# Two PSUM banks for the decays and two for the copies of C, made a step ahead, in a Mamba scan

## The diff under test

The three decay banks become two, and the bank gained becomes a second one for the copies of C. With two decay banks every `next_decay` makes the decay one scan earlier in the count than before, and still waits for the same scan. The copy for the even state of step k+1 is now always made in step k, and waits for the weighing before the last one.

```diff
@@ -23,7 +23,7 @@
 GROUPS, GROUP_STEPS = BLK // GW, NS // PAIR
 STEPS, PER_STEP = GROUPS * GROUP_STEPS, GW * PAIR
 SCANS = STEPS * PER_STEP
-RING_V, RING_DA, RING_BC = 4, 3, 2
+RING_V, RING_DA, RING_C, RING_BC = 4, 2, 2, 2
 B_LEAD, B_LOAD_LEAD, C_LOAD_LEAD = 2, 3, (2, 1)
 W_TILES, W_RING = 2 * DI // P, 4
 
@@ -210,7 +210,7 @@
         ln_shift = sb("ln_shift", [P, TT])
 
         ps = [ctx.enter_context(nc.psum_tensor(f"ps{i}", [P, 512], F32)) for i in range(8)]
-        y_ps, da_ps, c_ps = ps[0:2], ps[2:5], ps[5]
+        y_ps, da_ps, c_ps = ps[0:2], ps[2:4], ps[4:6]
 
         small = ["a_neg", "w_norm", "conv_w", "conv_b", "b_dt", "skip"]
         small_loaded = sem("small_loaded")
@@ -581,9 +581,9 @@
 
                 at = weighed_at(k, n)
                 act.wait_ge(c_loaded[n][k % RING_BC], 16 * (STEPS // RING_BC * b + k // RING_BC + 1))
-                if not (first and at == 0):
-                    act.wait_ge(weighed, WEIGHED * b + at)
-                act.activation(c_ps[:], c_bc[:, k % RING_BC, n], ACT.Copy).then_inc(c_copied, 1)
+                if not (first and at < RING_C):
+                    act.wait_ge(weighed, WEIGHED * b + at - RING_C + 1)
+                act.activation(c_ps[at % RING_C][:], c_bc[:, k % RING_BC, n], ACT.Copy).then_inc(c_copied, 1)
 
             def take_y(b, g):
 
@@ -625,8 +625,6 @@
 
                 for k in range(STEPS):
                     next_decay(k, 0)
-                    if (k - 1) % STEPS in ODD_ON_DVE and not (first and k == 0):
-                        copy_c(b, k, 0, first)
                     if k > 0:
                         consume(b, jobs_at(k - 1, 1, first, last))
                     elif not first:
@@ -635,8 +633,10 @@
                     next_decay(k, 2)
                     if k in ODD_ON_DVE:
                         copy_c(b, k, 1, first)
-                    else:
+                    if k + 1 < STEPS:
                         copy_c(b, k + 1, 0, first)
+                    elif not last:
+                        copy_c(b + 1, 0, 0, False)
                     consume(b, jobs_at(k, 0, first, last))
                     next_decay(k, 3)
                     if k % GROUP_STEPS == 0:
@@ -839,11 +839,11 @@
 
             def weigh(b, k, n):
 
-                at = WEIGHED * b + weighed_at(k, n)
-                dve.wait_ge(c_copied, at + 1)
+                at = weighed_at(k, n)
+                dve.wait_ge(c_copied, WEIGHED * b + at + 1)
                 dve.wait_ge(scanned, SCANS * b + PER_STEP * k + GW * (n + 1))
                 h = v[:, k % RING_V, :, n]
-                dve.tensor_tensor(h, h, c_ps[:].unsqueeze(1).to_broadcast([P, GW, L]), ALU.mult).then_inc(weighed, 1)
+                dve.tensor_tensor(h, h, c_ps[at % RING_C][:].unsqueeze(1).to_broadcast([P, GW, L]), ALU.mult).then_inc(weighed, 1)
 
             for kind, i, d in PROLOGUE:
                 consume(-1, [(kind, i, d)], PROLOGUE_BANKS)
```

## What the kernel has to compute

```python
# x: 8 sequences x 512 tokens x 512; inner width 1024, 16 states
deltaA = exp(einsum('bld,dn->bldn', delta, A))
deltaBu = einsum('bld,bln,bld->bldn', delta, B, u)
def step(h, inputs):
    dA_t, dBu_t, C_t = inputs
    h = h * dA_t + dBu_t
    y = einsum('bdn,bn->bd', h, C_t)
    return h, y
...
y = y * silu(res)
out = y @ W_out + x
# then layernorm, and a mixture of 8 experts (2 per token) with a shared one, and a layernorm
```

## Where the time went without the edit

| | |
|---|---|
| time, median of 3 | 3141.18 us (3136.89 to 3143.22) |
| profiled execution, its own time | 3133.72 us |
| its span | 3131.9 us |
| busy, VectorE / ScalarE / GpSimd / TensorE, of the span | 66% / 55% / 66% / 80% |
| busy in the 260 us from 840 to 1100, VectorE / ScalarE / GpSimd | 234.56 / 197.12 / 241.21 us |
| mean of one: scan L838, weighing L846 | 1207, 1196 ns |
| mean of one: decay L578, copy of C L586 | 687, 597 ns |
| mean of one: GpSimd inputs L414, odd state L422 | 4540, 2357 ns |

### One profiled run, no edit

How to read it: one execution, slowest core, us unless ns; L and a number is a source line. 1 busy time by engine, 2 the same in 40 slices (tenths; PEclk the granted TensorE clock), 3 DMA queues, 4 the chain that set the end, 5 groups by cost and what they waited for, 6 DMA issues and landing times. The chain is left out here.

```text
span 3131.9 us, 38287 instructions
## 1 busy us (share of the span) xinstructions
PE 2507.7 (80%) x10090; PEld 1531.5 (49%) x10091; DVE 2067.8 (66%) x2584; ACT 1720.5 (55%) x2716; POOL 2067.7 (66%) x888
## 2 busy tenths in 40 slices
PE   6678678777787887876977866668489999999887
PEld 2344444444554554554544444535255565565544
DVE  2689989989989998998998998844011111111555
ACT  4777867877786786787787786533012121211221
POOL 0998998998998998999899899921611111110332
PEclk9799889889888988988988998679799999999998
DMA  3444545555545454554554544525932222222443
GB/s 111 158 161 161 166 151 176 173 158 168 172 154 174 158 170 159 173 167 165 167 166 149 173 161 145 180 76 198 145 92 67 61 66 67 63 64 71 143 142 114
DMA packets 196137, 437.46 MB, mean 140 GB/s; under 512 B 33616, under 2 KB 33744, under 8 KB 194656
## 3 DMA queue, kind: packets, MB, share of 16 engines
q1 hardware_dynamic: 166848, 370.11, 37.7%
q0 software_dynamic: 12960, 35.73, 4.3%
q10 hardware_dynamic: 16128, 29.37, 2.5%
HBM read 396.77 MB, written 38.34 MB: 139 GB/s over the span
## 5 line engine op out<-in xcount | busy, mean ns | idle before, releaser
L838 DVE TENSOR_TENSOR_SCAN v<-ps,v 128x512 f32<-128x512 f32 x1024 | 1196.9, 1207 | 138.8 <-ACT ps L578 107.6
L414 POOL TENSOR_TENSOR v<-du,b_bc 128x2048 f32<-128x2048 f32 x256 | 1160.1, 4540 | 60.0 <-PE ps L731 54.9
L578 ACT ACTIVATE ps<-delta,a_neg 128x512 f32<-128x512 f32 x1024 | 689.3, 687 | 317.8 <-DVE v L838 302.5
L731 PE MATMUL ps<-ident,v 128*128 128x128 f32 x4096 | 596.6, 300 | 206.3 <-POOL v L422 170.0
L731 PEld LDWEIGHTS ps<-ident,v 128*128 128x128 f32 x4096 | 533.7, 156 | 358.8 <-POOL v L422 186.5
L702 PE MATMUL ps<-xn_t,w_in 128*128 128x512 f32 x1024 | 527.8, 665 | 156.8 <-DVE u L804 94.9
L1201 PE MATMUL moe_ps<-w,xt 128*128 (+1 forms) x1664 | 513.4, 462 | 1.8 <-ACT xt L1297 1.5
L846 DVE TENSOR_TENSOR v<-v,ps 128x1024 f32<-128x1024 f32 x352 | 420.9, 1196 | 16.6 <-issue 8.7
L422 POOL TENSOR_TENSOR v<-v,c_bc 128x1024 f32<-128x1024 f32 x160 | 377.1, 2357 | 78.3 <-DVE v L838 78.3
L702 PEld LDWEIGHTS ps<-xn_t,w_in 128*128 128x128 f32 x1024 | 207.5, 213 | 402.0 <-issue 256.4
L1109 POOL DMA_INDIRECT xg<-x_dram,got x72 | 68.6, 953 | 495.7 <-PE moe_ps L1192 456.4
(11 more groups left out here) (144 smaller groups left out, 2278.5 us busy)
## 6 DMA issues: line engine op xcount, KB each, us to landing
b_bc<-bc_rows_dram SPq DMA_DIRECT2D x256, 512.0 KB, 4.3
c_bc<-bc_rows_dram SPq DMA_DIRECT2D x512, 256.0 KB, 3.6
w_in<-w_in_dram SPq DMA_DIRECT2D x128, 256.0 KB, 4.1
y_rows_dram<-y ACTq DMA_DIRECT2D x72, 256.0 KB, 2.0
xg<-x_dram SPq DMA_DIRECT2D x64, 256.0 KB, 2.8
w<-w_dram SPq DMA_DIRECT2D x9, 1408.0 KB, 19.2
out_dram<-y ACTq DMA_DIRECT2D x40, 256.0 KB, 3.1
x_in<-x_dram SPq DMA_DIRECT2D x8, 1024.0 KB, 7.7
```

The lines of the kernel that those rows point to most:

```text
L414: pool.tensor_tensor(v[:, k % RING_V], du[:, GW * g:GW * (g + 1)].unsqueeze(2).to_broadcast(each), b_bc[:, k % RING_BC].unsqueeze(1).to_br ...
L578: act.activation(da_ps[s % RING_DA][:], delta[:, blk], ACT.Exp, scale=a_neg[:, blk, state:state + 1]).then_inc(da_made, 1)
L731: return pe.matmul(y_ps[tt // 2][:, (tt % 2 * GW + j) * P:(tt % 2 * GW + j + 1) * P], src[:, tt * P:(tt + 1) * P], ident[:], is_transpose= ...
L838: dve.tensor_tensor_scan(h, da_ps[s % RING_DA][:], h, 0.0, ALU.mult, ALU.add).then_inc(scanned, 1)
```

## Forecast, written ahead of the run

VectorE and GpSimd were taken to share the bound, busy 235 and 241 of 260 us per sequence. Stalls of 14 us, 65% passed on (9), less 2, gave 7 to 8 us, some 60 over eight: 3203 us, range 3155 to 3265.

## Timing with the edit

Run time went up by 2.0%.

The changed kernel takes 3202.51 us (median, 3195.5 to 3207.2) against 3139.03 us (3134.22 to 3143.22) of the kernel before in the same comparison: 63.5 us more, a ratio of 1.0195 (95% interval 1.0177 to 1.0212). A second comparison gave 1.0189 (1.0170 to 1.0208). The profiled execution took 3207.2 us, its span is 3205.4 us.

A forecast was written before the change was run, and what follows sets the result against it.

The forecast's parts named there:

- Ordinary steps lose nothing, since a decay of 0.69 us fits beside a scan: Mamba stage, ordinary steps: losing a decay in hand does no harm, as VectorE has another 1.2 us scan to do meanwhile.
- Behind a long block of ScalarE the third scan of a step stalls by one scan and one weighing, about 2.3 us: After a step's fourth decay: with two banks, the third scan waits about 2.3 us for a decay behind ScalarE's long job.
- the block that the forecast took as its example: ScalarE's softplus from 830.34 to 833.53 us: the third scan, begun near 831.84, would want a decay ending near 834.2.
- Four such full stalls and 0.3 to 1.6 us at six others, 14 us per sequence: VectorE's scans behind SiLU with table loads and two softplus (full stalls), and six smaller places: 14 us per sequence.
- 65% of it is passed on: Of 14 us of stalls per sequence, 9 reach the end; VectorE's waits for GpSimd and TensorE take some.
- The copies made a step ahead give 2 us per sequence, 16 us: ScalarE's copies of C: jobs behind them start earlier, above all the convolution's first tap; a gain of 2 us per sequence.
- The order of the copies could be a cost of its own: ScalarE's order: early copies stand before decays and delay them; two banks alone would then take 3165 to 3185 us; no chance given.

## Afterwards

### Why the prediction was right, and where it was not

The forecast was 3203 us, some 60 us more; measured were 3202.5 us and 63.5 us more. The main cause of the loss is the decay bank that was taken away: with two decay banks alone, and the copies of C as before, the kernel took 3222.74 us, 1.0226 of the kernel before (3153.48 us on that chip), more than the whole change at 1.0195 and 1.0189.

- *Ordinary steps lose nothing, since a decay of 0.69 us fits beside a scan.* Right in the main. With SiLU left out of both kernels only 25.4 of the 63.5 us remained, and with the softplus block dealt out between decays the changed kernel came to 1.0042 of the kernel before, 13 us. In the sequence that was read, all ten stalls of the changed kernel stand behind other jobs of ScalarE.
- *Behind a long block of ScalarE the third scan of a step stalls by one scan and one weighing, about 2.3 us.* Right: at the block that the forecast took as its example the changed kernel stalls for 2.33 us where there was no stall; at SiLU the stalls grew from 2.53, 1.82 and 1.53 us to 4.76, 4.33 and 3.76.
- *Four such full stalls and 0.3 to 1.6 us at six others, 14 us per sequence.* Right as a sum. In the sequence read there were five full ones (2.1 to 2.5 us) and five others (0.3 to 1.8 us), 15.4 us in all. Over the layer the scans' waits for decays grew from 107.6 to 218.8 us, and an eighth of that growth is 13.9 us.
- *65% of it is passed on.* The forecast took this share from no row. As a number it held: with the two banks alone the waits for decays grew by 109.2 us and the start of the last scan moved by 71.5 us (2059.4 to 2130.9), 65%; with the whole change by 111.2 and 68 us, 61%. In the changed kernel VectorE's waits for GpSimd's inputs fell from 25.8 to 6.6 us, for TensorE from 23.5 to 14.8, for the convolution's first tap from 66.2 to 56.5 and for the copies of C from 7.7 us to nothing, which is about what was absorbed. But it is no constant of the kernel, and looks more like an amount than a share. What was absorbed (growth of the waits less the shift of the last scan) is 43.2 us of 111.2 in the changed kernel, 37.7 of 109.2 with the banks alone, and 44.8 of 63.9 with the softplus dealt out, where only 30% came through. Without SiLU in either kernel it is 24.9 of 46.4. So it looks as if other waits take up a first part of the new stalls, 25 to 45 us, and what comes on top costs its full length: dealing out the softplus took away 47.3 us of waits and 46 to 48 us of time. This is read from the traces of these pairs; no run tested it.
- *The copies made a step ahead give 2 us per sequence, 16 us.* This term was too large. Against the two banks alone the whole change is better by 3.5 to 4.5 us at the last scan, and by 10 to 12 us by the ratios. The copies did stop waiting (117.6 us with the two banks alone, 1.1 us with the whole change), but ScalarE then waited in front of its decays, 485.2 us instead of 376.8. The convolution's updates on VectorE waited 60.5 us instead of 70.2, with the two banks alone 64.6: the earlier tap gave 4 us. The 0.23 us that VectorE waited per tap before did vanish at four of five places of the sequence that was read, but that is 1 us.
- *The order of the copies could be a cost of its own* was a rival in the runs, not in the forecast; it fell with the run of two decay banks alone, which was slower than the whole change and not faster.

That the forecast came within 1 us of the median is luck in part. The sum of the forecast, 14 us at 65% less 2 us, is 7.1 us per sequence and 57 us over eight; the forecast stands 62 us above the 3141.18 us of the kernel before, so 5 us were rounded up. The copies' term, too large by 4 to 14 us, pulled the other way, and the 65% had no source. Two comparisons of the same pair of kernels differ by 5 us themselves (63.5 and 58.7 us).

The size of the stalls at SiLU comes from the length of its block. In step 16 it is, from 1007.54 to 1013.86 us, two activations of 1.9 us and two table loads of 1.28 us. The Trainium skill, "ScalarE: Activation LUTs", section "What ACT_TABLE_LOAD costs", states about 1283 ns for the load, and the trace agrees with 1.28 us; it adds a drain of about 1380 ns to every switch, and this trace shows none: the first activation starts 0.02 us after its load has ended, and the load 0.02 us after the work before it.

### What to carry to other kernels

Size a ring of buffers between two engines by the longest block that the producer does between two products, and not by the mean: here a decay costs 0.69 us against a scan of 1.2 us, and yet one bank of three was worth 2.3%, since ScalarE leaves its decays for 3 to 7 us eight times a sequence. Three banks did not cover the longest of these blocks either: scans stalled 1.5 to 2.5 us behind SiLU. Before a bank is moved, look at both users' waits on the engine that is the bound: 78.9 us of ScalarE's idle time in front of the copies was worth some 2 to 12 us. And when a ring must be short, cut the producer's long blocks and put its products between the pieces: that took back 46 to 48 of the 63.5 us here, with the same work done, and was worth nothing with three banks. Last, be careful with a fixed share when stalls are priced: here the part that disappeared in other waits was 25 to 45 us in every pair, and the share that came through went from 30% to 65%.

### What the hardware showed that was not expected

TensorE's mean granted clock fell from 0.903 to 0.883 of full speed, and its projections (L702) went from 665 to 684 ns each, 18 us more of busy time over 1024. It is not the cause of the loss: with two decay banks alone the clock was 0.892 to 0.895 against 0.897 to 0.900 of the kernel before, and the 69 us were lost all the same; with the softplus dealt out it was 0.890 to 0.894, and 16 us were lost. VectorE's waits for TensorE fell by 8.7 us in the changed kernel. GpSimd's rose from 54.9 to 64.9 us, but with two decay banks alone they stayed at 53.2 us.

Once per pass of the loop over sequences, VectorE and ScalarE both stand still for 1 to 2 us with nothing that the profile shows as a releaser. VectorE of the changed kernel, at one such place:

```profile
864.25 1.22 DVE L838 TENSOR_TENSOR_SCAN v<-ps,v 128x512 f32<-128x512 f32 x1 [2.18 <-issue]
866.74 1.22 DVE L846 TENSOR_TENSOR v<-v,ps 128x1024 f32<-128x1024 f32 x1 [1.26 <-issue]
```

The kernel before shows the same at 837.32 us (1.86) and 840.44 us (1.90). It stands at the loop's turn. The Trainium skill, "Runtime: NRT & Kernel Launch", section "Instruction fetch mechanics", states that a taken branch to a page not at hand stalls the engine until it is fetched; the place of the stalls fits that. So does the traffic: the instruction queue (q14) moved 6 packets from 860 to 870 us and 8 from 1120 to 1130 us, at two such turns of the changed kernel, and none to two in every 10 us between them. No run here took the branch away to test it.
